# A four-layer graph network: edge tiles of 124 rows in place of 128

## Chip, cores and metric

The kernel runs as one program on one core of a Trainium2 chip. The metric is the time of one execution on the device, in microseconds (us); the profile gives the span from the first to the last instruction of one profiled execution.

## The reference

The input is a graph of 12,500 nodes with 96 features each and 212,500 directed edges (100,000 random pairs in both directions and a loop on each node), sorted by destination. Four layers follow one another; each gathers features by source node, forms a message per edge, sums the messages by destination and runs a two-step dense update, a residual and a layer norm:

```python
# layer 0
msg = relu(x[src] + edge_attr_32 @ We + be)
h = x + segment_sum(msg, dst);  h = relu(h @ W1 + b1) @ W2 + b2
x = layernorm(x + relu(batchnorm(h)))
# layer 1
h = gelu(x @ W_pre + b_pre);  msg = h[src] * edge_attr_96
z = x + segment_sum(msg, dst);  y = gelu(gelu(z @ W1 + b1) @ W2 + b2)
x = layernorm(x + (z + y))
# layer 2
h = segment_sum(x[src], dst) + (1 + eps) * x
x = layernorm(x + relu(batchnorm(relu(h @ W1 + b1) @ W2 + b2)))
# layer 3
e = relu(concat(x[src], x[dst]) @ Wm1 + bm1) @ Wm2 + bm2;  m = segment_sum(e * edge_attr_96, dst)
x = layernorm(x + (relu(concat(x, m) @ Wu1 + bu1) @ Wu2 + bu2))
```

Everything is float32.

## The kernel before

**Tiles.** The sorted edges are cut into groups of 512 (`GE = P * J`, with `P = 128` partitions and `J = 4` edges per partition); the host pads them to 416 groups (`G`), a multiple of the 8 buffers (`SLOTS`). Nodes are cut into 25 chunks (`NCH`) of 512 columns (`CB`). Because the edges are sorted by destination, the 512 edges of a group end in a window of under 64 neighbouring nodes (`WIN`), so the sum by destination is a product with a 0/1 matrix `hot` [128, 4 x 64] that says which window column each edge goes to.

**One group, layer by layer.** SyncE (SP) loads the group's source numbers (`idx`, L331) and its edge attributes (`attr`, L339 or L342). GpSimd (POOL) waits for `idx` and issues four indirect DMAs (L481), one for each `j`; each fetches 128 rows of 384 bytes (96 floats) from the layer's table in DRAM into `gat`. VectorE (DVE) builds `hot` (L848) and the message: layer 0 adds the attribute product (L548 on TensorE) and ScalarE (ACT) applies the relu (L752); layer 1 multiplies by the attributes (L983); layer 2 uses the rows as they are; layer 3 has TensorE add the destination part (L605) and the transposed gathered rows (L607) in PSUM, ACT applies the relu (L755), TensorE makes the second product (L548) and DVE multiplies by the attributes (L998). TensorE (PE) then sums by window (L541, four matmuls that show as eight) and DVE adds the 96 x 64 window to `aggT` (L859).

**Order.** Every engine has its own program; semaphores tie them. The buffer of group g is loaded again for group g + 8 once the window of g has been added (`window_added`; in layer 3 the `idx` load waits for `pre_ready` of TensorE). So POOL can run up to eight groups ahead of the sums. `laps` writes the loop out: it runs `2 * LAP` groups alone and then, after each `LAP = 16` groups, puts one node chunk's dense update between the groups. After the last group of a layer come the last chunk and, after layers 0 and 2, a batch norm and a pass over all 25 chunks that writes the next layer's table; POOL waits for the last store of a table (`stored`) before it gathers from it. If the host's edges did not fit the windows, a slow general path would run (`general`); with these edges it does not, at 512 or at 496 edges a group.

Of the kernel before, what the change touches and what calls it, by code (L numbers as in the profile page):

```python
# [26 lines left out]
P = 128  # L27
# [4 lines left out]
CB = P * J  # L32
# [5 lines left out]
STAGES = 6  # L38
PRIME = 2

# [50 lines left out]
def laps(eng, n_chunks, lap, lag):  # L91
# [30 lines left out]
def build(nc, a, n_nodes, n_groups):  # L122
# [4 lines left out]
    LAP = G // (NCH + 1)  # L127
    BEFORE = 2 * LAP + first_step(LAP) + 1
    assert CA * NCH == N and LAP * (NCH + 1) == G and LAP % (2 * SLOTS) == 0
    GP = G // 4  # L130

    with ExitStack() as ctx:
# [16 lines left out]
        gat = sb("gat", [P, SLOTS, J * D])  # L149
        attr = sb("attr", [P, SLOTS, GE])  # L150
        idx = sb("idx", [P, SLOTS, J], I32)
        drow = sb("drow", [P, ROWSLOTS, GE], I32)
        bwin = sb("bwin", [WIN, ROWSLOTS, D])
        raw = sb("raw", [P, 2, J * D])
        msg = sb("msg", [P, 2, J * D])
        hot = sb("hot", [P, 4, J * WIN])
        hotT = sb("hotT", [WIN, 2, GE])
        hid = sb("hid", [D + 1, 2, GE])
        rel = sb("rel", [P, G * J])
        first_bc = sb("first_bc", [P, G])  # L160
# [3 lines left out]
        nrm = sb("nrm", [P, 2, J * D])  # L164
        iota = sb("iota", [P, CB])
        part = sb("part", [P, 1])
        chunk0 = sb("chunk0", [P, NCH])
        ident = sb("ident", [P, P])
        bn = sb("bn", [D, NCH * 6])
        bnv = sb("bnv", [D, 8])  # L170
        st = sb("st", [P, 2, J * 6])
        mv = sb("mv", [P, 2, J * 2])
        vare = sb("vare", [P, 2, J])
        rstd = sb("rstd", [P, 2, J])
        neg_half = sb("neg_half", [P, J])
        eps_row = sb("eps_row", [P, J])
        lo = sb("lo", [P, 4])
        hi = sb("hi", [P, 4])
        span = sb("span", [P, 4])
        off = sb("off", [P, J])  # L180
        table_in = sb("table_in", [D, 1])
        root = sb("root", [P, J])
        guess = sb("guess", [P, J])
        better = sb("better", [P, J])
        w = sb("w", [P, WCOLS])
# [5 lines left out]
        dst_rows_tmp = attr[0:GP, 0:4, :].bitcast(I32)  # L191
        tabs = drow[:, :, :].rearrange("p s e -> p (s e)").bitcast(F32)[:, 0:4 * J * D]
        tabs = tabs.rearrange("p (b e) -> p b e", b=2)
        dst_cols_tmp = drow[:, :, :].rearrange("p s e -> p (s e)")[:, 0:G * J]
# [12 lines left out]
        ps = [ctx.enter_context(nc.psum_tensor(f"ps{i}", [P, 512], F32)) for i in range(8)]  # L207
# [14 lines left out]
        attr_loaded = [sem(f"attr_loaded{q}") for q in range(SLOTS)]  # L222
        gathered = [sem(f"gathered{q}") for q in range(SLOTS)]
# [98 lines left out]
        def _(sp):  # L322
            def load_indices(l, g, early=False):
# [7 lines left out]
                sp.dma_start(idx[:, q, :], a["src_cols"][:, bass.ds(g.value(J), J)]).then_inc(idx_loaded[q], 16)  # L331

            def load_attributes(l, g, early=False):
# [18 lines left out]
            sp.dma_start(w[:, 0:half], a["weights"][:, 0:half]).then_inc(stored[0], 16)  # L352
            sp.dma_start(w[:, half:WCOLS], a["weights"][:, half:WCOLS]).then_inc(stored[1], 16)
# [7 lines left out]
            sp.dma_start(first_bc[:, :], bounds_dram[0:1, :].to_broadcast([P, G])).then_inc(bounds_loaded, 16)  # L361
# [9 lines left out]
            def load_rows(g):  # L371
# [4 lines left out]
                sp.dma_start(drow[0:WIN, rs, :], a["dst_rows"][bass.ds(g.value(), 1), :].to_broadcast([WIN, GE])  # L376
# [9 lines left out]
            def store_chunk(l, c):  # L386
# [5 lines left out]
                for table, source in {  # L392
# [5 lines left out]
                    sp.dma_start(table.rearrange("(r j) d -> r (j d)", j=J)[bass.ds(c.value(P), P), :], source  # L398
                                 ).then_inc(stored[b], 16)

            for l in range(4):
                with sp.If(general == 0):

                    sp_lag = SLOTS + 3
                    for g, c, stage in laps(sp, NCH, LAP, sp_lag):
# [18 lines left out]
                with sp.Else():  # L424
# [7 lines left out]
                    with sp.Fori(0, G) as i:  # L432
# [26 lines left out]
        def _(pool):  # L459
# [14 lines left out]
            pool.affine_select(out=ident[:, :], in_=ident[:, :], pattern=[[-1, P]],  # L474
# [58 lines left out]
        def _(pe):  # L533
            def window_sums(l, g, lhs):
# [17 lines left out]
            def mlp_chunk(l, c, stage=None):  # L552
# [27 lines left out]
                if l == 1 and due(l, stage, 5):  # L580
# [3 lines left out]
                    for j in range(J):  # L584
                        mm = pe.transpose(ps[BACK[l]][0:D, j * P:(j + 1) * P], nrm[:, 0, j * D:(j + 1) * D],
# [6 lines left out]
            for l in range(4):  # L592
                lag = [1, 0, 0, 3][l]
                with pe.If(general == 0):
                    for s, c, stage in laps(pe, NCH, LAP, lag):
# [5 lines left out]
                        if l == 3 and g.within(G):  # L601
# [24 lines left out]
                with pe.Else():  # L626
                    with pe.Fori(0, G) as i:
# [5 lines left out]
                        if l == 3:  # L633
                            rows = 16 * slow_gathers[l]
                            pe.wait_ge(slow_gathered[l], g.value(rows, rows))
                            for j in range(J):
                                for half in range(2):
                                    mm = pe.matmul(ps[4][0:D, j * P:(j + 1) * P], gat[:, half, j * D:(j + 1) * D],
                                                   ident[:, :], start=(half == 0), stop=(half == 1))
# [5 lines left out]
                        with pe.Fori(0, NCH) as k:  # L645
                            pe.wait_ge(slow_hot, i * NCH + (k + (l * G * NCH + 1)))
                            for j in range(J):
                                mm = pe.matmul(ps[0][0:D, :], msg[:, 0, j * D:(j + 1) * D],
                                               hot_wide[:, j * CB:(j + 1) * CB], start=(j == 0), stop=(j == J - 1))
# [18 lines left out]
                def features_major(l, c):  # L668
                    if c.within(NCH):
# [4 lines left out]
                        for j in range(J):  # L674
                            mm = pe.transpose(ps[BACK[l] + b][0:D, j * P:(j + 1) * P],
# [4 lines left out]
                for s in steps(pe, NCH, STEP["table"], 2):  # L680
# [3 lines left out]
                    if c.within(NCH):  # L684
# [4 lines left out]
                        if l == 0:  # L689
                            mm = edge_product(hid[:, b, :], 4 + b, wt("Wpre", D + 1))  # L690
# [432 lines left out]
```

## Time and profile before

| | |
|---|---|
| median of 3 runs | 8758.88 us (8713.02 to 8963.78) |
| span of the profiled execution | 8790.9 us |
| POOL busy | 6459.8 us (73%) |
| TensorE matmul busy | 5327.6 us (61%) |
| VectorE busy | 2234.4 us (25%) |
| ScalarE busy | 872.3 us (10%) |
| mean granted TensorE clock | 0.931 |
| indirect DMAs | 6656 (1664 per layer) |

The span of the profiled execution stands 32 us above the median of the runs. Busy time does not count instructions that only wait, branch or set registers. A queue line (SPq, POOLq) is the engine's sequencer. "L481" is line 481 of the kernel.

### The profile page before, as it was taken

How to read it: one execution, taken by the hardware profiler on the slowest of the kernel's cores; microseconds unless marked ns; L12 is line 12 of the kernel's file. 1: busy time of each engine (PE TensorE's matmuls, PEld its weight loads, DVE VectorE, ACT ScalarE, POOL GpSimd, SP SyncE). 2: the span in 40 equal slices, each digit the busy share in tenths (PEclk: the TensorE clock that was granted, in tenths of full speed). 3: DMA queues.
4: the chain of work that ended last, by engine and by line, in shares of the span. 5: the costliest groups of instructions: out<-in, count | busy, mean ns of one | idle time of the engine just before them, and what ended most of it. 6: DMA issues, size and time to landing. Idle time of an engine off the chain costs nothing.

```text
span 8790.9 us, 107091 instructions
## 1 busy us (share of the span) xinstructions
PE 5327.6 (61%) x25678; PEld 4228.1 (48%) x25678; DVE 2234.4 (25%) x6695; ACT 872.3 (10%) x1434; POOL 6459.8 (73%) x6773
## 2 busy tenths in 40 slices
PE   6777777777333333333333333333359999999999
PEld 5666666666322222222222222222247777676776
DVE  2222222223222222222211111111142323323323
ACT  1111111112100000000000000000031111111111
POOL 7777777775677777777677777777757777767766
PEclk9999999999999999999999999999996858857867
DMA  3222222221333333333211111111124434434433
GB/s 85 55 54 55 55 55 54 55 55 48 80 78 83 80 81 79 80 79 80 65 40 40 40 40 40 40 40 40 40 80 106 114 93 111 114 92 114 112 95 97
DMA packets 680841, 624.50 MB, mean 71 GB/s; under 512 B 408744, under 2 KB 531369, under 8 KB 680585
## 3 DMA queue, kind: packets, MB, share of 16 engines
q0 software_dynamic: 212992, 327.58, 15.9%
q1 hardware_dynamic: 467793, 296.27, 12.4%
q8 instruction: 23, 0.38, 0.0%
q14 instruction: 33, 0.27, 0.0%
HBM read 598.60 MB, written 24.58 MB: 71 GB/s over the span
## 4 chain that ended last, share of the span: by engine, by line
POOL 63%; issue 23%; PE 10%; DVE 1%; DMA 1%; POOLq 0%; ACT 0%; SPq 0%; DVEq 0%; ACTq 0%
POOL gat L481 63%; PE ps L607 3%; PE ps L605 3%; PE ps L548 2%; PE ps L541 2%; DVE nrm L887 0%; PE ps L664 0%; DVE st L867 0%; DMA aggT<-in_xT 0%; POOLq L489 0%; PE ps L573 0%; DMA gat<-tab_a,idx 0%; POOLq L504 0%; PE ps L566 0%; DMA idx<-in_src_cols 0%
## 5 line engine op out<-in xcount | busy, mean ns | idle before, releaser
L541 PE MATMUL ps<-hot,msg 128*96 128x64 f32 x9984 | 1699.3, 344 | 1547.9 <-DVE msg L983 1094.2
L541 PEld LDWEIGHTS ps<-hot,msg 128*96 128x96 f32 x9984 | 1541.9, 252 | 1702.0 <-issue 1150.6
L481 POOL DMA_INDIRECT gat<-tab_a,idx x1664 | 1608.8, 967 | 595.8 <-issue 493.9
L481 POOL DMA_INDIRECT gat<-tab_h,idx x1664 | 1611.6, 969 | 517.1 <-issue 506.8
L481 POOL DMA_INDIRECT gat<-in_x,idx x1664 | 1598.5, 961 | 517.1 <-issue 505.6
L481 POOL DMA_INDIRECT gat<-tab_x,idx x1664 | 1576.0, 947 | 527.0 <-issue 506.8
L541 PE MATMUL ps<-hot,gat 128*96 128x64 f32 x3328 | 637.2, 373 | 1328.8 <-DMA gat<-tab_x,idx 1328.8
L541 PEld LDWEIGHTS ps<-hot,gat 128*96 128x96 f32 x3328 | 567.7, 275 | 1427.1 <-issue 1325.9
L859 DVE TENSOR_TENSOR aggT<-aggT,ps 96x64 f32 x1664 | 362.1, 218 | 2329.2 <-PE ps L541 2059.9
L548 PE MATMUL ps<-w,attr 33*128 33x96 f32 x3328 | 840.0, 431 | 29.6 <-issue 29.6
L548 PEld LDWEIGHTS ps<-w,attr 33*128 33x128 f32 x3328 | 740.1, 325 | 111.8 <-issue 66.0
L607 PEld LDWEIGHTS ps<-ident,gat 128*96 128x96 f32 x3328 | 503.5, 208 | 444.1 <-issue 444.1
L848 DVE TENSOR_TENSOR hot<-iota,rel 128x256 f32<-128x256 f32 x1664 | 700.2, 421 | 48.8 <-issue 25.1
L605 PE MATMUL ps<-hotT,bwin 64*96 64x512 f32 x832 | 595.6, 804 | 72.9 <-DMA gat<-tab_a,idx 51.9
L548 PE MATMUL ps<-w,hid 97*128 97x96 f32 x3528 | 618.0, 335 | 0.0
L607 PE MATMUL ps<-ident,gat 128*96 128x128 f32 x3328 | 615.9, 344 | 0.0
L548 PEld LDWEIGHTS ps<-w,hid 97*128 97x128 f32 x3528 | 598.1, 255 | 0.3
L998 DVE TENSOR_TENSOR msg<-ps,attr 128x384 f32<-128x384 f32 x416 | 231.7, 557 | 1231.3 <-PE ps L548 1208.0
L978 DVE TENSOR_TENSOR raw<-ps,gat 128x384 f32<-128x384 f32 x416 | 232.0, 558 | 1229.9 <-DMA gat<-in_x,idx 1180.4
L983 DVE TENSOR_TENSOR msg<-gat,attr 128x384 f32<-128x384 f32 x416 | 233.4, 561 | 1166.2 <-DMA gat<-tab_h,idx 1166.2
L728 ACT ACTIVATE buf_b<-ps,w 96x500 f32<-96x500 f32 (+1 forms) x100 | 67.8, 678 | 4003.3 <-PE ps L564 3867.6
L755 ACT ACTIVATE hid<-ps,w 96x512 f32<-96x512 f32 x416 | 284.6, 684 | 1621.2 <-PE ps L607 1618.4
(89 smaller groups left out, 2206.8 us busy)
## 6 DMA issues: line engine op xcount, KB each, us to landing
attr<-in_attr SPq DMA_DIRECT2D x832, 192.0 KB
drow<-in_dst_rows SPq DMA_DIRECT2D x416, 128.0 KB
idx<-in_src_cols SPq DMA_DIRECT2D x1664, 2.0 KB
gat<-in_x,idx POOLq DMA_INDIRECT x1664
attr<-in_attr0T SPq DMA_DIRECT2D x416, 64.0 KB
gat<-tab_h,idx POOLq DMA_INDIRECT x1664
gat<-tab_x,idx POOLq DMA_INDIRECT x1664
gat<-tab_a,idx POOLq DMA_INDIRECT x1664
```

The source lines that it names most:

```text
L481: pool.indirect_dma_start(out=gat[:, to, j * D:(j + 1) * D], out_offset=None, in_=table, in_offset=bass.IndirectOffsetOnAxis(ap=idx[:, ind ...
L541: mm = pe.matmul(ps[b][0:D, 0:WIN], lhs[:, j * D:(j + 1) * D], hot[:, g.slot(4), j * WIN:(j + 1) * WIN], start=(j == 0), stop=(j == J - 1))
L548: mm = pe.matmul(ps[bank][:, j * D:(j + 1) * D], lhs[:, j * P:(j + 1) * P], weights, start=True, stop=True)
L605: pe.matmul(ps[4 + b][0:D, :], bwin[:, rs, :], hotT[:, b, :], start=True, stop=False)
L607: mm = pe.matmul(ps[4 + b][0:D, j * P:(j + 1) * P], gat[:, g.slot(SLOTS), j * D:(j + 1) * D], ident[:, :], start=False, stop=(j == J - 1))
L728: act.activation(hidden_t[:, 0:size], ps[MM1[l]][0:D, 0:size], f1, bias=wt(f"b1_{l}" if l < 3 else "bu1")).then_inc(t_ready, 1)
L755: act.activation(hid[0:D, b, :], ps[4 + b][0:D, :], ACT.Relu, bias=wt("bm1")).then_inc(hid_ready, 1)
L848: dve.tensor_tensor(hot[:, g.slot(4), :].rearrange("p (j w) -> p j w", j=J), iota[:, 0:WIN].unsqueeze(1).to_broadcast([P, J, WIN]), rel[:, ...
L859: dve.tensor_tensor(window, window, ps[g.slot(2)][0:D, 0:WIN], ALU.add).then_inc(window_added, 1)
L978: dve.tensor_tensor(raw[:, b, :], ps[2 + b][:, 0:J * D], gat[:, q, :], ALU.add).then_inc(raw_ready, 1)
L983: dve.tensor_tensor(msg[:, b, :], gat[:, q, :], attr[:, q, 0:J * D], ALU.mult).then_inc(msg_ready, 1)
L998: dve.tensor_tensor(msg[:, b, :], ps[2 + b][:, 0:J * D], attr[:, q, 0:J * D], ALU.mult).then_inc(msg_ready, 1)
```

## The change

The edge tile gets 124 partitions (`P = 124`) and a group 496 edges, so there are 432 groups. Buffers keep 128 partitions (`LANES`), node chunks keep 512 columns. An indirect DMA fetches 124 rows. The attributes of layers 1 and 3, which one DMA of 128 rows loaded, come in two DMAs of 112 rows (`EVEN`) and 12 rows, with a semaphore for each, and VectorE waits for both. The weights are loaded with 112 rows in place of 128 (97 of them are used). The `idx` load has 124 rows; the attributes of layer 0 and the destination rows of layer 3 keep 32 and 64 rows and are 496 columns wide. Matmuls over edges use 124 rows or columns. `laps` runs 48 groups (`PRE`) before its first node chunk in place of 32, and one chunk after each 16 groups as before. The slow general path and the remaining functions get the same replacements of 128 by `LANES` or `P`.

```diff
@@ -24,19 +24,22 @@
 ACT = mybir.ActivationFunctionType
 AX = mybir.AxisListType
 
-P = 128
+LANES = 128
+P = 124
 D = 96
 DE = 32
 J = 4
 GE = P * J
-CB = P * J
+CB = LANES * J
 WIN = 64
 STEP = dict(norm=3, back=3, new_x=3, table=4, rows=5)
 SLOTS = 8
 ROWSLOTS = 4
 EPS = 1e-5
 STAGES = 6
+LAP_GROUPS = 16
 PRIME = 2
+EVEN = 112
 
 
 _BLOCKS = [("Wpre", D), ("Wm2", D), ("We", D), ("Wm1a", D), ("Wm1b", D), ("W1_0", D), ("W1_1", D),
...
@@ -99,14 +102,14 @@
 
     for s in range(lag):
         yield Step(s), None, None
-    with eng.Fori(0, 2 * lap // SLOTS) as i:
+    with eng.Fori(0, before // SLOTS) as i:
         for s in range(SLOTS):
             yield Step(lag + s, i, SLOTS), None, None
     with eng.Fori(0, n_chunks - 2) as i:
         for s in range(lap):
-            yield Step(lag + 2 * lap + s, i, lap), *chunk(s, Step(0, i, 1))
+            yield Step(lag + before + s, i, lap), *chunk(s, Step(0, i, 1))
     for s in range(lap + lag):
-        yield Step(n_chunks * lap + lag + s), *chunk(s, Step(n_chunks - 2))
+        yield Step(before + (n_chunks - 2) * lap + lag + s), *chunk(s, Step(n_chunks - 2))
 
 
 def first_step(lap):
...
@@ -124,9 +127,10 @@
     NCH = -(-N // CB)
     CA = N // NCH
     NP = NCH * CB
-    LAP = G // (NCH + 1)
-    BEFORE = 2 * LAP + first_step(LAP) + 1
-    assert CA * NCH == N and LAP * (NCH + 1) == G and LAP % (2 * SLOTS) == 0
+    LAP = LAP_GROUPS
+    PRE = G - (NCH - 1) * LAP
+    BEFORE = PRE + first_step(LAP) + 1
+    assert CA * NCH == N and LAP % (2 * SLOTS) == 0 and PRE % SLOTS == 0 and PRE >= 2 * LAP and G % 4 == 0 and G <= 4 * LANES
     GP = G // 4
 
     with ExitStack() as ctx:
...
@@ -336,11 +341,13 @@
 
                     sp.wait_ge(window_added, g.value(1, l * G + 1))
                 if l == 0:
-                    sp.dma_start(attr[0:DE, q, :], a["attr0T"][:, bass.ds(g.value(GE), GE)]
+                    sp.dma_start(attr[0:DE, q, 0:GE], a["attr0T"][:, bass.ds(g.value(GE), GE)]
                                  ).then_inc(attr_loaded[q], 16)
                 else:
-                    sp.dma_start(attr[:, q, 0:J * D], a["attr96"][bass.ds(g.value(P), P), :]
+                    sp.dma_start(attr[0:EVEN, q, 0:J * D], a["attr96"][bass.ds(g.value(P), EVEN), :]
                                  ).then_inc(attr_loaded[q], 16)
+                    sp.dma_start(attr[EVEN:P, q, 0:J * D], a["attr96"][bass.ds(g.value(P, EVEN), P - EVEN), :]
+                                 ).then_inc(attr_rest_loaded[q], 16)
 
             sp.dma_start(dst_rows_tmp, a["dst_groups"]).then_inc(dst_loaded, 16)
             sp.dma_start(dst_cols_tmp, a["dst_cols"]).then_inc(dst_loaded, 16)
...
@@ -349,8 +356,8 @@
                 load_indices(0, Step(g), True)
 
             half = WCOLS // 2
-            sp.dma_start(w[:, 0:half], a["weights"][:, 0:half]).then_inc(stored[0], 16)
-            sp.dma_start(w[:, half:WCOLS], a["weights"][:, half:WCOLS]).then_inc(stored[1], 16)
+            sp.dma_start(w[0:EVEN, 0:half], a["weights"][0:EVEN, 0:half]).then_inc(stored[0], 16)
+            sp.dma_start(w[0:EVEN, half:WCOLS], a["weights"][0:EVEN, half:WCOLS]).then_inc(stored[1], 16)
 
             sp.wait_ge(bounds_found, 2)
             sp.dma_start(bounds_dram[0:1, :].rearrange("a (p k) -> (a p) k", k=4), lo[0:GP, :]
...
@@ -479,8 +486,8 @@
 
                 for j in range(J):
                     pool.indirect_dma_start(
-                        out=gat[:, to, j * D:(j + 1) * D], out_offset=None, in_=table,
-                        in_offset=bass.IndirectOffsetOnAxis(ap=idx[:, indices, j:j + 1], axis=0),
+                        out=gat[0:P, to, j * D:(j + 1) * D], out_offset=None, in_=table,
+                        in_offset=bass.IndirectOffsetOnAxis(ap=idx[0:P, indices, j:j + 1], axis=0),
                     ).then_inc(done, 16)
 
             def gather_group(l, table, g):
...
@@ -538,14 +545,14 @@
 
                 pe.wait_ge(window_added, g.value(1, l * G + SLOTS - 1))
                 for j in range(J):
-                    mm = pe.matmul(ps[b][0:D, 0:WIN], lhs[:, j * D:(j + 1) * D],
-                                   hot[:, g.slot(4), j * WIN:(j + 1) * WIN], start=(j == 0), stop=(j == J - 1))
+                    mm = pe.matmul(ps[b][0:D, 0:WIN], lhs[0:P, j * D:(j + 1) * D],
+                                   hot[0:P, g.slot(4), j * WIN:(j + 1) * WIN], start=(j == 0), stop=(j == J - 1))
                 mm.then_inc(seg_done, 1)
 
-            def edge_product(lhs, bank, weights):
+            def edge_product(lhs, bank, weights, rows=P):
 
                 for j in range(J):
-                    mm = pe.matmul(ps[bank][:, j * D:(j + 1) * D], lhs[:, j * P:(j + 1) * P], weights,
+                    mm = pe.matmul(ps[bank][0:rows, j * D:(j + 1) * D], lhs[:, j * rows:(j + 1) * rows], weights,
                                    start=True, stop=True)
                 return mm
 
...
@@ -602,10 +609,10 @@
                             b, rs = g.slot(2), g.slot(ROWSLOTS)
                             pe.wait_ge(gathered[g.slot(SLOTS)], slot_value(g, l, 16 * J))
                             pe.wait_ge(hotT_ready, g.value(1, 1))
-                            pe.matmul(ps[4 + b][0:D, :], bwin[:, rs, :], hotT[:, b, :], start=True, stop=False)
+                            pe.matmul(ps[4 + b][0:D, 0:GE], bwin[:, rs, :], hotT[:, b, 0:GE], start=True, stop=False)
                             for j in range(J):
                                 mm = pe.matmul(ps[4 + b][0:D, j * P:(j + 1) * P],
-                                               gat[:, g.slot(SLOTS), j * D:(j + 1) * D], ident[:, :],
+                                               gat[0:P, g.slot(SLOTS), j * D:(j + 1) * D], ident[0:P, 0:P],
                                                start=False, stop=(j == J - 1))
                             mm.then_inc(pre_ready, 1)
                         g = s.back(2)
...
                             if l == 1:
                                 dve.wait_ge(gathered[q], slot_value(s, l, 16 * J))
                                 dve.wait_ge(attr_loaded[q], slot_value(s, n_attr[l], 16))
-                                dve.tensor_tensor(msg[:, b, :], gat[:, q, :], attr[:, q, 0:J * D],
+                                dve.wait_ge(attr_rest_loaded[q], slot_value(s, n_attr[l] - 1, 16))
+                                dve.tensor_tensor(msg[0:P, b, :], gat[0:P, q, :], attr[0:P, q, 0:J * D],
                                                   ALU.mult).then_inc(msg_ready, 1)
...
```

## Rows read from the trace of the kernel before

**Rows 1.** The page: span, busy time of each engine, chain that ended last.

```profile
span 8790.9 us, 107091 instructions
PE 5327.6 (61%) x25678; PEld 4228.1 (48%) x25678; DVE 2234.4 (25%) x6695; ACT 872.3 (10%) x1434; POOL 6459.8 (73%) x6773
POOL 63%; issue 23%; PE 10%; DVE 1%; DMA 1%; POOLq 0%; ACT 0%; SPq 0%; DVEq 0%; ACTq 0%
```

**Rows 2.** Line L481: durations in ns, first and last start, what POOL waited for.

```profile
L481 POOL DMA_INDIRECT gat<-in_x,idx x1664: 938/944/2475, 11.1 to 2117.5; - x185
L481 POOL DMA_INDIRECT gat<-tab_h,idx x1664: 940/944/1685, 2234.4 to 4351.8; - x185
L481 POOL DMA_INDIRECT gat<-tab_x,idx x1664: 940/944/1197, 4373.0 to 6454.8; - x185
L481 POOL DMA_INDIRECT gat<-tab_a,idx x1664: 938/944/1454, 6561.7 to 8755.8; - x185
  issue: 2013.0, 6597
  DMA idx<-in_src_cols: 144.0, 59
```

**Rows 3.** The page: DMA queues (packets, MB, time as share of 16 engines).

```profile
q0 software_dynamic: 212992, 327.58, 15.9%
q1 hardware_dynamic: 467793, 296.27, 12.4%
```

**Rows 4.** Timeline in layer 1: start us, length us, engine, line, tiles [idle before].

```profile
3499.43 0.94 POOL L481 DMA_INDIRECT gat<-tab_h,idx  x1 [0.30 <-issue]
3500.37 1.53 PE L541 MATMUL ps<-hot,msg 128*96 128x64 f32 x8 [3.57 <-DVE msg L983]
3501.01 0.33 SPq L331 DMA_DIRECT2D idx<-in_src_cols  x1
...
3509.50 0.56 DVE L983 TENSOR_TENSOR msg<-gat,attr 128x384 f32<-128x384 f32 x1 [3.56 <-DMA gat<-tab_h,idx]
3509.56 1.31 POOL L481 DMA_INDIRECT gat<-tab_h,idx  x1 [0.30 <-issue]
```

**Rows 5.** Windows inside layers 0, 1, 2 and 3: busy us of each engine, clock.

```profile
core 0: us, PE busy (x) PEld busy (x) DVE busy (x) ACT busy (x) POOL busy (x), PEclk, DMA share, GB/s
100.00:2100.00 2000.00, 1465.02 (x6428) 1258.44 (x6427) 462.67 (x1211) 237.29 (x441) 1518.07 (x1581) 1.00 0.23 55
2300.00:4300.00 2000.00, 726.08 (x3420) 580.30 (x3420) 550.95 (x1639) 122.01 (x161) 1521.24 (x1572) 1.00 0.32 80
4400.00:6400.00 2000.00, 698.26 (x3291) 563.49 (x3290) 239.77 (x823) 30.98 (x46) 1513.06 (x1599) 1.00 0.18 40
...
6600.00:8750.00 2150.00, 2078.42 (x10822) 1528.53 (x10820) 717.59 (x2069) 313.92 (x477) 1574.45 (x1629) 0.73 0.40 106
```

**Rows 6.** Layer 3, a stretch at full and one at half clock.

```profile
7308.00:7318.00 10.00, 10.00 (x73) 7.44 (x73) 4.72 (x12) 1.66 (x3) 7.70 (x8) 1.00 0.49 143
7800.00:7813.00 13.00, 13.00 (x51) 9.65 (x51) 3.07 (x8) 1.37 (x2) 7.26 (x8) 0.50 0.30 80
```

**Rows 7.** Timeline in these stretches: L605 of two consecutive groups, and L541.

```profile
7312.60 1.10 PE L605 MATMUL ps<-hotT,bwin 64*96 64x512 f32 x2
7316.19 1.10 PE L605 MATMUL ps<-hotT,bwin 64*96 64x512 f32 x2
...
7803.43 2.02 PE L605 MATMUL ps<-hotT,bwin 64*96 64x512 f32 x2
7808.84 1.43 PE L541 MATMUL ps<-hot,msg 128*96 128x64 f32 x8
7810.20 2.02 PE L605 MATMUL ps<-hotT,bwin 64*96 64x512 f32 x2
```

**Rows 8.** Waits of SP's queue over the whole span: total us, times, longest.

```profile
SPq L331 <- DVE aggT L859: 5002.6, 1224, 22.9
```

**Rows 9.** Timeline at the start: loads into 128 and into 1 partition.

```profile
18.21 0.35 SPq L361 DMA_DIRECT2D first_bc<-bounds_dram  x1
18.61 0.28 SPq L362 DMA_DIRECT2D buf_a<-bounds_dram  x1
```

**Rows 10.** Chain at the end of layer 0: start us, length us, what.

```profile
2117.50 4.50 DMA gat<-in_x,idx
```

More of the change, by code:

```diff
@@ L88, in steps, with laps @@
         yield Step(s)
-def laps(eng, n_chunks, lap, lag):
+def laps(eng, n_chunks, lap, lag, before):
     first = first_step(lap)
@@ L148, in build @@
         aggT = sb("aggT", [D, NP + WIN])
[L149 to L152, printed above, removed]
+        gat = sb("gat", [LANES, SLOTS, J * D])
+        attr = sb("attr", [LANES, SLOTS, CB])
+        idx = sb("idx", [LANES, SLOTS, J], I32)
+        drow = sb("drow", [LANES, ROWSLOTS, CB], I32)
         bwin = sb("bwin", [WIN, ROWSLOTS, D])
[L154 to L160, printed above, removed]
+        raw = sb("raw", [LANES, 2, J * D])
+        msg = sb("msg", [LANES, 2, J * D])
+        hot = sb("hot", [LANES, 4, J * WIN])
+        hotT = sb("hotT", [WIN, 2, CB])
+        hid = sb("hid", [D + 1, 2, CB])
+        rel = sb("rel", [LANES, G * J])
+        first_bc = sb("first_bc", [LANES, G])
         first_i = sb("first_i", [1, G + 1], I32)
@@ L163, in build @@
         buf_b = sb("buf_b", [D, 2, CB])
[L164 to L168, printed above, removed]
+        nrm = sb("nrm", [LANES, 2, J * D])
+        iota = sb("iota", [LANES, CB])
+        part = sb("part", [LANES, 1])
+        chunk0 = sb("chunk0", [LANES, NCH])
+        ident = sb("ident", [LANES, LANES])
         bn = sb("bn", [D, NCH * 6])
         bnv = sb("bnv", [D, 8])
[L171 to L180, printed above, removed]
+        st = sb("st", [LANES, 2, J * 6])
+        mv = sb("mv", [LANES, 2, J * 2])
+        vare = sb("vare", [LANES, 2, J])
+        rstd = sb("rstd", [LANES, 2, J])
+        neg_half = sb("neg_half", [LANES, J])
+        eps_row = sb("eps_row", [LANES, J])
+        lo = sb("lo", [LANES, 4])
+        hi = sb("hi", [LANES, 4])
+        span = sb("span", [LANES, 4])
+        off = sb("off", [LANES, J])
         table_in = sb("table_in", [D, 1])
[L182 to L185, printed above, removed]
+        root = sb("root", [LANES, J])
+        guess = sb("guess", [LANES, J])
+        better = sb("better", [LANES, J])
+        w = sb("w", [LANES, WCOLS])
         def wt(name, rows=D):
@@ L206, in build @@
         MM1, MM2, TR, BACK = [4, 4, 4, 6], [5, 5, 5, 7], [0, 6, 0, 6], [2, 7, 2, None]
-        ps = [ctx.enter_context(nc.psum_tensor(f"ps{i}", [P, 512], F32)) for i in range(8)]
+        ps = [ctx.enter_context(nc.psum_tensor(f"ps{i}", [LANES, 512], F32)) for i in range(8)]
         weights_loaded = sem("weights_loaded")
@@ L222, in build @@
         attr_loaded = [sem(f"attr_loaded{q}") for q in range(SLOTS)]
+        attr_rest_loaded = [sem(f"attr_rest_loaded{q}") for q in range(SLOTS)]
         gathered = [sem(f"gathered{q}") for q in range(SLOTS)]
@@ L404, in _ @@
                     sp_lag = SLOTS + 3
-                    for g, c, stage in laps(sp, NCH, LAP, sp_lag):
+                    for g, c, stage in laps(sp, NCH, LAP, sp_lag, PRE):
                         early = l == 0 and g.i is None and g.const < SLOTS
@@ L473, in _ @@
             pool.wait_ge(pool_consts, 8)
-            pool.affine_select(out=ident[:, :], in_=ident[:, :], pattern=[[-1, P]],
+            pool.affine_select(out=ident[:, :], in_=ident[:, :], pattern=[[-1, LANES]],
                                compare_op=ALU.not_equal, fill=1.0, base=0,
@@ L594, in _ @@
                 with pe.If(general == 0):
-                    for s, c, stage in laps(pe, NCH, LAP, lag):
+                    for s, c, stage in laps(pe, NCH, LAP, lag, PRE):
                         if l == 0 and s.within(G):
@@ L637, in _ @@
                                 for half in range(2):
-                                    mm = pe.matmul(ps[4][0:D, j * P:(j + 1) * P], gat[:, half, j * D:(j + 1) * D],
-                                                   ident[:, :], start=(half == 0), stop=(half == 1))
+                                    mm = pe.matmul(ps[4][0:D, j * P:(j + 1) * P], gat[0:P, half, j * D:(j + 1) * D],
+                                                   ident[0:P, 0:P], start=(half == 0), stop=(half == 1))
                             mm.then_inc(slow_pre, 1)
@@ L747, in _ @@
                     else:
-                        for g, c, stage in laps(act, NCH, LAP, 1 if l == 0 else 2):
+                        for g, c, stage in laps(act, NCH, LAP, 1 if l == 0 else 2, PRE):
                             b = g.slot(2)
@@ L970, in _ @@
                 with dve.If(general == 0):
-                    for s, c, stage in laps(dve, NCH, LAP, lag):
+                    for s, c, stage in laps(dve, NCH, LAP, lag, PRE):
                         if s.within(G):
```

73 lines of the change are left out of this document (37 added, 36 removed).

## The prediction

> **What bounds the kernel now.** I read the page's busy times and its chain of the last work first. POOL is busy for 6459.8 of 8790.9 us, and the chain is 63% POOL and 23% "issue" [rows 1]. The view of the gather line says what that is: 1664 indirect DMAs a layer, each 944 ns in the median, with 2013.0 us of idle time ahead of 6597 of them, so 305 ns each, that nothing in the profile explains (dispatch), and 144.0 us of waiting for index loads in all [rows 2]. The same rows give the pace. In layer 0 it is (2117.5 - 11.1) / 1663 = 1.267 us per DMA, in layer 1 1.273, in layer 2 1.252, in layer 3 1.319 [rows 2]. The mean of the first three, 1.264, is 944 ns of work, 305 ns of gap and 15 ns of stretch: where VectorE runs a two-input operation beside it, one DMA takes 1.31 us [rows 4]. The four stretches last 2106.4, 2117.4, 2081.8 and 2194.1 us, 8499.7 in all; the other 291.2 us of the span (start, tails, batch norms, table passes) lie outside them [rows 2].
>
> In layers 0 to 2 nothing else is near the bound. A group takes 4 x 1.264 = 5.06 us, of which TensorE is busy 1465.02/2000, so 3.71 us, in layer 0, and 1.8 us in layers 1 and 2; VectorE is busy at most 28% [rows 5]. Layer 3 is different: TensorE is busy 2078 of 2150 us at a mean granted clock of 0.73 [rows 5], a mixture of the levels 2.4 and 1.2 GHz. With continuous matmuls a group takes 7316.19 - 7312.60 = 3.59 us at 2.4 GHz and 7810.20 - 7803.43 = 6.77 us at 1.2 GHz [rows 6, 7]. A mean of 0.73 is 54% of the time at half. Of 2194 us that is 1185 us with 1185/6.77 = 175 groups; the other 1009 us carry 241 groups, 4.19 us each, between TensorE's 3.59 and POOL's 5.06. So layer 3 is bound by TensorE half of the time and by POOL in the rest.
>
> **The count of DMAs.** 432 groups in place of 416 make 1728 indirect DMAs a layer, +3.85%. With 1727 intervals and today's 1.264 us, layers 0 to 2 would take 3 x 1727 x 1.264 = 6549 us, 243 more than now (6305.6). This is the certain cost. To pay for it the instruction has to fall by 1.264 x (1 - 1663/1727) = 47 ns; with layer 3's share (below) by 60 ns.
>
> **The price of one indirect DMA.** What the change wants to alter is how many DMA engines an instruction serves. The queue of the gathers holds 212,992 packets, 32 per DMA, and 327.58 MB, 49,216 bytes per DMA [rows 3]: 128 x 384 = 49,152 bytes of data and 64 bytes more, which fits 16 data packets of eight rows and 16 packets of 4 bytes, one of each for each engine. After it, four engines get 31 rows each. The trace has no indirect DMA with another count, so the split of the 944 ns is unknown. If all of it were work per engine, four engines would take 944/4 = 236 ns. If none were, it would stay at 944, or fall to 944 x 124/128 = 914 if it is work per row. If the rows are written in turns of sixteen, one for each engine, 31 turns in place of 8 could raise it to 3658 ns. I take thirds, since nothing favours one of them: 315 ns per engine (19.7 each), 315 ns per row, 314 ns fixed. That gives 79 + 305 + 315 = 699 ns, and a pace of 699 + 305 + 15 = 1.019 us. The size, 245 ns less, is a choice between bounds and not a reading; the sign rests on the packets, of which half are the 4-byte ones that exist per engine and not per row.
>
> A packet count of eight rows per engine [rows 3] agrees with a rule of the Trainium skill (DMA: Bandwidth & Descriptors, "Why a DMA increments its semaphore by 16 and not by 1"): a DMA runs on the largest number of engines up to 16 that divides the row counts of both sides, which for 124 is 4. The same section says that a DMA of this queue has all 16 engines post their completion whatever its shape. By that rule the 4-byte packets would stay 16; this speaks against a part of the gain and is the first rival.
>
> **Layers 0 to 2.** 3 x 1727 x 1.019 = 5279 us, against 6305.6: -1027. A group then takes 4.08 us. TensorE's 3.71 us in layer 0 still fit, with 0.37 to spare; this is the cover that ends first, and a pace under 0.93 us per DMA earns nothing more in layer 0. The eight matmuls of L541 take 1.53 us in layer 1 although the granted clock is 1.00 there [rows 4, 5]; in layer 3 they take 1.43 us at a grant of 0.50 [rows 6, 7], so I expect no further loss from a lower grant in layer 0.
>
> **Layer 3.** TensorE's work per group falls by about 1.5% (L605 and L607 stream 496 columns in place of 512; L548 and L541 stream the same), so 6.67 us at half clock. In the full-clock stretches a group takes between 3.59 and 4.08; I take 3.9. With the same 54% at half: 432 / (0.54/6.67 + 0.46/3.9) = 2169 us; with 60% at half, if denser work lowers the grant, 2247. I take 2210, +16. If POOL gains nothing: 432 / (0.54/6.67 + 0.46/4.19) = 2266, +72.
>
> **The transfers.** A row costs the queue 0.159 x 16 x 8790.9 / 106,496 = 210 ns per data packet, 26 ns a row (the 4-byte packets counted as nothing) [rows 3]. Thirty-one rows on one engine last 0.81 us in place of 0.21. Four DMAs of a group on four different quartets load each engine 0.81 us in 4.08; the loads beside them 12.4% over the span. So no engine fills up, and the 0.6 us later landing is hidden by the eight buffers; it shows only at the four ends of a layer, where the last gather lands 4.50 us after its start [rows 10]: +2 us in all, taken into the rounding.
>
> **SP's queue.** 864 more loads (of 12 rows), and some for the 16 further groups a layer, cost 0.33 us each [rows 4] on a queue that waits 5002.6 us for VectorE [rows 8]; in layer 3 its load grows from about 1.6 to 2.0 us per group of at least 3.59. Behind it wait the index loads, which POOL needs, but seven groups later. For loads on fewer engines than 16 the nearest row is one partition at 0.28 us against 0.35 for 128 [rows 9]: between -0.07 and, if the sequencer has to fill in, some tenths; I take 0. If this cover were gone, POOL would wait 0.33 us per group, 285 us over layers 1 and 3. **VectorE** waits for one more semaphore in these layers; behind the wait stand the message and the window sum. The 12 rows are issued right after the 112 and land groups ahead of use: 0. **The schedule of the chunks** moves by 16 groups at the start; the last chunk in the loop begins six groups before the end as before (group 426 of 432, 410 of 416): 0. The weights' load has 16 rows fewer: 0.
>
> **Sum.** 5279 + 2210 + 291 = 7780 us for the profiled execution, -11.5%; the median of the runs is 0.9964 of its span, so **7752 us**.
>
> **Rivals.** *(a) The sixteen completions stay.* Only the data half of the price per engine falls: 12 x 9.85 = 118 ns, and 10 for the rows, so 816 ns and a pace of 1.136. 5886 + 2230 + 291 = 8407, 8377 as a median (-4.4%). The rule above speaks for it; the rows cannot tell.
> *(b) POOL has no price per engine.* Constant: 6549 + 2266 + 291 = 9106, 9073 as a median, +3.6%. Per row: 914 ns, pace 1.234, 6393 + 2266 + 291 = 8950, 8918 as a median, +1.8%. For it: the 944 ns are the same in every layer, whatever the table. This is the case on the other side; it decides as soon as the instruction falls by less than 60 ns.
> *(c) Turns.* If each turn writes a row for each of the engines served, 31 turns cost 31/8 of what 8 did. With a third in the turns: 629 + 1219 = 1848 ns, a pace of 2.17, 6908 x 2.17 + 291 = 15,280, 15,230 as a median. The forecast's gain of 245 ns, less the 60 that pay for the groups, is undone once each of the 23 further turns costs over 8 ns. Nothing in the trace speaks for or against it.
> *(d) The price is mostly per engine.* At 540 ns (pace 0.86) layer 0 is bound by TensorE, 432 x 3.71 = 1603, layers 1 and 2 take 2 x 1727 x 0.86 = 2970, layer 3 2170: 7034, 7009 as a median, -20%.
> *(e) Something else takes the bound*, above all TensorE in layer 0 and the index loads: POOL is faster and waits. Some 8400 to 9000.
>
> **Chances.** Forecast 0.42; (a) 0.16; (b) 0.17, of it 0.06 per row; (c) 0.13; (d) 0.08; (e) 0.04. A difference of under 2% is about what this measurement can't tell from none. Faster by over 2%: 0.42 + 0.16 + 0.08 and a little of (e), less what of (a) is small: 0.65. Within 2%: 0.09. Slower: 0.26, half of it (c). The range runs from 7000, which takes in (d), to 9130, which takes in (b), and leaves out (c), 0.13, and a gain beyond (d).
>
> **What would show it.** The gather line: a median of about 700 ns and a first-to-last stretch of 1760 us in layers 0 to 2. The queue of the gathers: 8 packets per DMA if the completions follow the engines (55,296 in all), 20 if they do not. Layer 3 hardly shorter, at a mean clock near 0.7. A median of 914 to 944 ns would mean (b), one over it (c). The forecast is wrong in its size if the split is not in thirds, and in its layers if POOL shows waits for index loads well over 144 us.

## The result: 11,421.5 us, 30% slower, and the profile after

The changed kernel takes 11,421.5 us (11,420.61 to 11,436.89, 3 runs) against 8758.88: a ratio of 1.303, 95% interval 1.292 to 1.314. The forecast of 7752 us had the wrong sign, and the time lies outside its range of 7000 to 9130.

The page of the kernel after, its span, busy times, gather queue and the chain that ended last:

```profile
span 11419.5 us, 113990 instructions
PE 5946.2 (52%) x26606; PEld 4681.6 (41%) x26606; DVE 2323.6 (20%) x6887; ACT 885.7 (8%) x1466; POOL 9085.1 (80%) x7029
...
q0 software_dynamic: 442368, 339.85, 14.4%
...
POOL 76%; issue 21%; PE 1%; DVE 1%; DMA 1%; POOLq 0%; ACT 0%; SPq 0%; DVEq 0%; ACTq 0%
```

The gather line of the kernel after (L488; L481 before), to be read beside [rows 2]. The three figures behind the count are the shortest, the median and the longest duration in ns:

```profile
L488 POOL DMA_INDIRECT gat<-in_x,idx x1728: 1286/1290/2861, 17.9 to 2800.6; - x192
L488 POOL DMA_INDIRECT gat<-tab_h,idx x1728: 1286/1290/1995, 2918.3 to 5709.9; - x192
L488 POOL DMA_INDIRECT gat<-tab_x,idx x1728: 1286/1290/1522, 5731.3 to 8488.2; - x192
L488 POOL DMA_INDIRECT gat<-tab_a,idx x1728: 1286/1290/1673, 8595.2 to 11383.8; - x192
...
  issue: 2119.4, 6908
  DMA idx<-in_src_cols: 40.8, 4
```

One number has moved: an indirect DMA occupies POOL for 1290 ns in the median, not 944. The gap of dispatch is the same, 2119.4 / 6908 = 307 ns. POOL is still the bound: it and its dispatch are 97% of the chain, and it waits 40.8 us for index loads. The four stretches last 2782.7, 2791.6, 2756.9 and 2788.6 us, 11,119.8 in all; they were 8499.7 [rows 2]. Outside them lie 299.7 us, 8.5 more than before. The 2620 us more in the stretches divide so: the 256 further DMAs at the old mean pace of 8499.7 / 6652 = 1.278 us are 327 us; 346 ns more on each of 6908 intervals are 2390; and 97 come back, nearly all in layer 3, where TensorE used to hold POOL up.

Layer 3 shows that. The window of its stretch in the kernel after (columns as in [rows 5]):

```profile
8595.00:11384.00 2789.00, 2639.91 (x11380) 1936.93 (x11381) 773.27 (x2155) 323.92 (x500) 2262.57 (x1728) 0.59 0.35 85
```

TensorE is busy 95% of it at a mean granted clock of 0.59, yet POOL waited only once there for an index load, for 10.0 us. At POOL's new pace a group takes 6.46 us. TensorE's group took 3.59 us at full clock and 6.77 at half clock [rows 6, 7], so at a mixture of the two it keeps up.

The queue row holds a clue, if it is divided out. 442,368 / 6912 = 64 packets per DMA, where [rows 3] had 32, although there is less to move. And 339.85 MB / 6912 = 49,168 bytes. The rows need 124 x 384 = 47,616 bytes, and sixteen closing entries of 4 bytes (one per engine, as in the kernel before) another 64. The 1488 bytes that are left are 12 x 31 x 4. That is what comes out if each of the **twelve engines that carry no row gets 31 entries of 4 bytes**, as many as each of the four has rows. The row gives totals only, so this split is a reading; the queues of the experiments put it to the test with other row counts.

### The profile page after: what moved, and what is told of

Its sections match the earlier page's. It is cut to its first block, busy times and chain, and to the rows that moved or that the text cites. A ratio compares the mean times of both kernels' runs of the same rounds, so it can differ in the third digit from the quotient of the medians.

```text
span 11419.5 us, 113990 instructions
## 1 busy us (share of the span) xinstructions
PE 5946.2 (52%) x26606; PEld 4681.6 (41%) x26606; DVE 2323.6 (20%) x6887; ACT 885.7 (8%) x1466; POOL 9085.1 (80%) x7029
## 3 DMA queue, kind: packets, MB, share of 16 engines
q0 software_dynamic: 442368, 339.85, 14.4%
## 4 chain that ended last, share of the span: by engine, by line
POOL 76%; issue 21%; PE 1%; DVE 1%; DMA 1%; POOLq 0%; ACT 0%; SPq 0%; DVEq 0%; ACTq 0%
POOL gat L488 76%; DVE nrm L894 0%; PE ps L671 0%; DVE st L874 0%; DMA aggT<-in_xT 0%; POOLq L496 0%; PE ps L555 0%; POOLq L511 0%; PE ps L548 0%; PE ps L612 0%; PE ps L614 0%; DMA drow<-in_dst_cols 0%; PE ps L682 0%; DVE mv L879 0%; PE ps L580 0%
## 5 line engine op out<-in xcount | busy, mean ns | idle before, releaser
L548 PE MATMUL ps<-hot,msg 124*96 124x64 f32 x10368 | 1856.9, 357 | 2768.3 <-DVE msg L991 1704.5
L548 PEld LDWEIGHTS ps<-hot,msg 124*96 124x96 f32 x10368 | 1693.3, 265 | 2935.8 <-issue 1749.4
L488 POOL DMA_INDIRECT gat<-tab_h,idx x1728 | 2266.7, 1312 | 536.6 <-issue 526.1
L488 POOL DMA_INDIRECT gat<-tab_a,idx x1728 | 2263.6, 1310 | 536.2 <-issue 526.2
L488 POOL DMA_INDIRECT gat<-in_x,idx x1728 | 2257.9, 1307 | 541.2 <-issue 540.9
L488 POOL DMA_INDIRECT gat<-tab_x,idx x1728 | 2231.9, 1292 | 546.3 <-issue 526.2
L548 PE MATMUL ps<-hot,gat 124*96 124x64 f32 x3456 | 661.6, 373 | 1979.5 <-DMA gat<-tab_x,idx 1979.5
L555 PE MATMUL ps<-w,attr 33*124 33x96 f32 x3456 | 849.3, 425 | 34.8 <-issue 34.8
L612 PE MATMUL ps<-hotT,bwin 64*96 64x496 f32 x864 | 749.3, 964 | 137.8 <-DMA gat<-tab_a,idx 129.1
L555 PEld LDWEIGHTS ps<-w,attr 33*124 33x124 f32 x3456 | 745.3, 318 | 118.9 <-issue 71.2
L614 PE MATMUL ps<-ident,gat 124*96 124x124 f32 x3456 | 760.5, 392 | 0.0
L555 PE MATMUL ps<-w,hid 97*124 97x96 f32 (+1 forms) x3656 | 750.9, 379 | 0.0
L855 DVE TENSOR_TENSOR hot<-iota,rel 124x256 f32<-124x256 f32 x1728 | 727.3, 421 | 51.9 <-issue 27.4
L555 PEld LDWEIGHTS ps<-w,hid 97*124 97x124 f32 (+1 forms) x3656 | 731.6, 298 | 0.3
```

Of the source, the lines that this page charges most:

```text
L488: pool.indirect_dma_start(out=gat[0:P, to, j * D:(j + 1) * D], out_offset=None, in_=table, in_offset=bass.IndirectOffsetOnAxis(ap=idx[0:P, ...
L548: mm = pe.matmul(ps[b][0:D, 0:WIN], lhs[0:P, j * D:(j + 1) * D], hot[0:P, g.slot(4), j * WIN:(j + 1) * WIN], start=(j == 0), stop=(j == J ...
L555: mm = pe.matmul(ps[bank][0:rows, j * D:(j + 1) * D], lhs[:, j * rows:(j + 1) * rows], weights, start=True, stop=True)
L612: pe.matmul(ps[4 + b][0:D, 0:GE], bwin[:, rs, :], hotT[:, b, 0:GE], start=True, stop=False)
L614: mm = pe.matmul(ps[4 + b][0:D, j * P:(j + 1) * P], gat[0:P, g.slot(SLOTS), j * D:(j + 1) * D], ident[0:P, 0:P], start=False, stop=(j == J ...
L855: dve.tensor_tensor(hot[0:P, g.slot(4), :].rearrange("p (j w) -> p j w", j=J), iota[0:P, 0:WIN].unsqueeze(1).to_broadcast([P, J, WIN]), re ...
```

## The experiments

The first four runs below shared a chip with the kernel before, whose median there was 8828 us (13 runs); the next four shared one where it took 8763 us, the last two one where it took 8840 (one run each). The first experiment was run ten times, every other one once. Their evidence is the median duration of 1664 and more gathers in each layer, which repeats from chip to chip: 1290 ns at 124 rows, 944 at 128 and 996 at 126, wherever they occur. An experiment that fetches less than its tile holds also clears `gat` once at the start, so that what is not fetched is zero (lines not shown).

I call "turns theory" the first reading of the result: an indirect DMA costs 824 ns and 15 ns for each row that one engine gets, through 944 ns at 8 rows and 1290 at 31.

**The rest of the change alone.**

```diff
-P = 124
+P = 128
```

> The changed kernel with its row count set back to 128 (416 groups): what is left of the change are the attribute loads in two parts (112 and 16 rows) and the weights' load of 112 rows. Turns theory (an indirect DMA costs 824 ns plus 15 ns for each row that one engine gets: 944 ns at 8 rows, 1290 ns at 31): gather median 944 ns, time as before, 8760 us within 1%. Rival (the split loads or their extra wait cost something by themselves): gather still 944 ns but a time above 8850 us.

Measured: 8845.4 us, ratio 1.003 (0.9998 to 1.0061) against the kernel before on the same chip, and the gather at 944 ns:

```profile
L488 POOL DMA_INDIRECT gat<-in_x,idx x1664: 938/944/2636, 11.6 to 2121.9; - x185
```

The split loads, their extra wait and the shorter weights' load cost at most 0.6%, and perhaps nothing.

**The 124 rows alone**, in the kernel before.

```diff
-out=gat[:, to, j * D:(j + 1) * D], ...
-ap=idx[:, indices, j:j + 1]
+out=gat[0:124, to, j * D:(j + 1) * D], ...
+ap=idx[0:124, indices, j:j + 1]
```

> The kernel before, 416 groups of 512, with one part of the change alone: the indirect DMAs fetch 124 rows. It leaves out the last 4 rows of every gather (they stay zero). Turns theory and the rival of a slower path for fewer than 16 engines: gather median 1290 ns, pace about 1.61 us, span about 1663 x 4 x 1.61 + 291 = 11,000 us. Rival (the slow gathers come from something else of the change, such as 124-row index loads or the two-part loads): 944 ns and 8760 us.

Measured: 10,965 us, and a median of 1290 ns in every layer:

```profile
L485 POOL DMA_INDIRECT gat<-in_x,idx x1664: 1286/1290/1746, 11.3 to 2684.6; - x185
L485 POOL DMA_INDIRECT gat<-tab_h,idx x1664: 1286/1290/1872, 2801.2 to 5484.2; - x185
L485 POOL DMA_INDIRECT gat<-tab_x,idx x1664: 1286/1290/1537, 5505.1 to 8159.9; - x185
L485 POOL DMA_INDIRECT gat<-tab_a,idx x1664: 1286/1290/1742, 8266.3 to 10933.0; - x185
```

This one edit brings 2137 us over the 8828 of its chip, four fifths of the 2663 that the whole change brought on its own chip. The whole change took 456 us more than this run, of which 256 more DMAs at some 1.6 us are 412.

**The whole change, gathering 112 of its 124 rows.** Its edit is that of the run above, made in the kernel after with 112 in place of 124.

> The changed kernel in full, 432 groups of 496, but the indirect DMAs fetch 112 rows, which 16 engines share, 7 each. It leaves out 12 of 124 rows of every gather (they stay zero). Turns theory: 824 + 7 x 15 = 929 ns, pace 1.25 us, span 1727 x 4 x 1.25 + 291 = 8,930 us or a little more. Rival of the slower path: 944 ns, as 16 engines are served. Rival that the rest of the change is slow: stays near 1290 ns and 11,400 us.

Measured: 9156 us. Its gather lines in layers 0 and 3, and the window of layer 3 (columns as in [rows 5]):

```profile
L492 POOL DMA_INDIRECT gat<-in_x,idx x1728: 930/937/2310, 17.1 to 2195.5; - x192
...
L492 POOL DMA_INDIRECT gat<-tab_a,idx x1728: 928/937/1362, 6799.4 to 9108.6; - x192
...
6799.00:9109.00 2310.00, 2242.68 (x11288) 1649.53 (x11289) 749.30 (x2143) 320.45 (x495) 1637.17 (x1728) 0.69 0.40 98
```

With 16 engines back, the 432 groups cost 4% and not 30%. The median is 937 ns, between the 929 of the turns theory and the 944 of its rival: 15 ns per row is too steep here. The time is 226 us above the 8930 expected, and most of that is layer 3. The expectation gave it POOL's pace, 2159 us; it took 2309, with TensorE busy 97% of the stretch.

**120 rows: fifteen engines, eight rows each.** In the kernel after, `P = 124` becomes `P = 120`.

> The changed kernel with 120 rows (448 groups of 480): 15 engines, 8 rows each. Turns theory: 824 + 8 x 15 = 944 ns, pace 1.265 us, span 1791 x 4 x 1.265 + 291 = 9,350 us. Rival (a slower path whenever fewer than 16 engines are served): 1290 ns, pace 1.61, 11,830 us. Rival (price per packet, 32 packets 944 ns, 64 packets 1290 ns): by the packets that the queue then shows, at 10.8 ns each.

Measured: 9713 us. The gather line:

```profile
L488 POOL DMA_INDIRECT gat<-in_x,idx x1792: 979/986/2455, 12.9 to 2358.5; - x200
```

All three expectations missed. The median of 986 ns is 42 over the 944 of eight rows on 16 engines and far from 1290; the price per packet gives 944 as well, since this queue too has 32 packets per DMA (229,376 / 7168). So serving fewer than 16 engines has a surcharge, but a small one. From 120 to 124 rows the instruction grows by 304 ns, while the rows of one engine go from 8 to 31.

I then fitted a new theory (the "packet theory"), with a price for each packet beyond an engine's first, set it against a straight line in the rows of one engine, and gave every layer its own row count.

**Four row counts in one kernel.**

```diff
+ROWS, WIDTH = [16, 64, 121, 119], [96, 96, 96, 96]
...
-def gather(table, to, indices, done):
+def gather(l, table, to, indices, done):
+    n, wide = ROWS[l], WIDTH[l]
...
-out=gat[:, to, j * D:(j + 1) * D], ...
-ap=idx[:, indices, j:j + 1]
+out=gat[0:n, to, j * D:(j + 1) * D], ...
+ap=idx[0:n, indices, j:j + 1]
```

The later mixed runs differ from this one in the four counts alone.

> The kernel before, with another number of rows per indirect DMA in each layer: 16, 64, 121 and 119 in layers 0 to 3 (16, 16, 11 and 7 engines, with 1, 4, 11 and 17 rows each). It leaves out the remaining rows of each gather (they stay zero). Packet theory, fitted to 112, 120, 124 and 128 rows: 888 ns, plus 7 per row of one engine, plus 42 if fewer than 16 engines are served, plus 71 for every further packet of an engine (an engine's packet holds at most 11 rows of 384 bytes): medians 895, 916, 1007, 1120 ns. Rival, a straight line in the rows of one engine for fewer than 16 engines (880 + 13.2 per row, through 120 and 124 rows) and 888 + 7 per row for 16: 895, 916, 1026, 1105. First theory (824 + 15 per row of one engine): 839, 884, 989, 1079.

```profile
L487 POOL DMA_INDIRECT gat<-in_x,idx x1664: 842/847/1918, 11.0 to 1956.7; - x185
L487 POOL DMA_INDIRECT gat<-tab_h,idx x1664: 899/903/1672, 2070.0 to 4109.9; - x185
L487 POOL DMA_INDIRECT gat<-tab_x,idx x1664: 1002/1013/1253, 4132.0 to 6323.3; - x185
L487 POOL DMA_INDIRECT gat<-tab_a,idx x1664: 1082/1093/1599, 6429.7 to 8865.1; - x185
...
q0 software_dynamic: 239616, 206.28, 11.2%
```

The tables name the layers, 0 to 3 from the top. Sixteen rows cost 847 ns, nearly as much as 128: **most of the instruction is fixed.** Both theories had 895 ns there, 48 too much, and 916 for 64 rows, which took 903. The 121 and 119 rows lie at 1013 and 1093 ns; the packet theory had 1007 and 1120, the line 1026 and 1105, so this run does not decide between them. It does end the turns theory in its first form (839, 884, 989 and 1079). Fewer rows (119) cost more than more rows (121).

> The kernel before with 125, 122, 95 and 126 rows per indirect DMA in layers 0 to 3 (5, 2, 5 and 14 engines, with 25, 61, 19 and 9 rows each; 3, 6, 2 and 1 packets per engine). It leaves out the remaining rows of each gather. Packet theory: medians 1247, 1712, 1134, 993 ns. Straight line: 1210, 1685, 1131, 999. First theory: 1199, 1739, 1109, 959.

```profile
L487 POOL DMA_INDIRECT gat<-in_x,idx x1664: 1205/1209/2230, 11.3 to 2539.5; - x185
L487 POOL DMA_INDIRECT gat<-tab_h,idx x1664: 1662/1667/2182, 2656.1 to 5961.7; - x185
L487 POOL DMA_INDIRECT gat<-tab_x,idx x1664: 1125/1129/1409, 5983.0 to 8369.3; - x185
L487 POOL DMA_INDIRECT gat<-tab_a,idx x1664: 992/996/1470, 8474.5 to 10742.9; - x185
```

The medians are 1209, 1667, 1129 and 996 ns. The straight line (1210, 1685, 1131, 999) is right within 18 ns, the packet theory is off by 38 and 45 on the first two. 95 rows on five engines cost 133 ns more than 126 on fourteen.

**Narrower rows, so fewer packets for the same 31 rows.**

```diff
+ROWS, WIDTH = [124, 124, 128, 128], [48, 24, 48, 96]
...
+    n, wide = ROWS[l], WIDTH[l]
+    table = table.rearrange("n (t d) -> (n t) d", d=wide)
...
+out=gat[0:n, to, j * D:j * D + wide], ...
```

> The kernel before with narrower table rows: the tables are read as rows of 48 floats (layers 0 and 2) or 24 floats (layer 1), 96 in layer 3, by 124, 124, 128 and 128 rows per indirect DMA. It leaves out the rest of each row and fetches other values than the reference. 124 rows keep 4 engines with 31 rows each, while an engine's packet can hold 22 rows of 192 bytes or 43 of 96: 2 packets, then 1, in place of 3. Packet theory: medians 1218, 1147, 944, 944 ns. Rival (only the rows of one engine count, however they are packed, or the bytes do not matter): 1290, 1290, 944, 944. Rival (bytes on one engine set it, since the writer waits for the transfers): it would fall with the bytes in layer 2 against layer 3 too.

```profile
L488 POOL DMA_INDIRECT gat<-in_x,idx x1664: 1286/1290/2068, 11.1 to 2663.8; - x185
L488 POOL DMA_INDIRECT gat<-tab_h,idx x1664: 1286/1290/1736, 2780.1 to 5498.5; - x185
L488 POOL DMA_INDIRECT gat<-tab_x,idx x1664: 940/944/1211, 5518.9 to 7600.1; - x185
L488 POOL DMA_INDIRECT gat<-tab_a,idx x1664: 938/944/1421, 7706.7 to 9866.7; - x185
...
q0 software_dynamic: 239616, 187.49, 13.4%
```

The medians are 1290, 1290, 944 and 944 ns. The packets did fall: 239,616 / 1664 = 144 for one DMA of each layer, and the packets per engine of the expectation, with the 16 closing ones, give 48 + 32 + 32 + 32, where 31 full rows on an engine made 64. With half and a quarter of the bytes, and with fewer packets, the instruction stays as it was. This ends the packet theory and any price of bytes. It also speaks against the idea that POOL waits for the transfers.

**126 rows, in full.**

```diff
-P = 124
+P = 126
```

> The changed kernel with 126 rows (424 groups of 504; 14 engines with 9 rows each in one packet, attributes in 112 and 14 rows). Packet theory: gather median 993 ns, pace about 1.315 us, span 1695 x 4 x 1.315 + 291 = 9,210 us. First theory: 959 ns, 8,980 us. Both slower than before (8,759 to 8,828).

Measured: 9315.8 us, 6.3% over the 8763 of its chip, and a median of 996 ns:

```profile
L488 POOL DMA_INDIRECT gat<-in_x,idx x1696: 992/996/2206, 26.7 to 2262.3; - x189
```

The time is 106 us above the packet theory's; as in the run with 112 rows, layer 3 took more than POOL's pace (2300 us against 2229). This is a third count that does not divide by 16, and it is slower too, by more than the 1.9% of its further groups.

**One, two, three and four engines, 31 rows on each.**

> The kernel before with 31, 62, 93 and 124 rows per indirect DMA in layers 0 to 3: 1, 2, 3 and 4 engines, always 31 rows on each engine that is served. It leaves out the remaining rows of each gather. Turns theory, now a straight line in the rows of one engine (about 882 + 13 per row for fewer than 16 engines): 1290 ns in all four layers. Rival, a price per row in all: 31 rows are far cheaper than 124, below 1000 ns. Rival, a price per engine served: a step from layer to layer, as 245 ns for 12 engines would be 20 each, so some 1230 in layer 0.

```profile
L487 POOL DMA_INDIRECT gat<-in_x,idx x1664: 1262/1267/1702, 11.1 to 2639.4; - x185
L487 POOL DMA_INDIRECT gat<-tab_h,idx x1664: 1265/1275/1997, 2755.0 to 5406.8; - x185
L487 POOL DMA_INDIRECT gat<-tab_x,idx x1664: 1276/1286/1460, 5427.0 to 8071.9; - x185
L487 POOL DMA_INDIRECT gat<-tab_a,idx x1664: 1286/1290/1790, 8177.6 to 10848.2; - x185
...
q0 software_dynamic: 425984, 209.65, 10.6%
```

Thirty-one rows in all take 1267 ns, 124 take 1290, so the expected 1290 in all four layers was up to 23 too much. Neither the rows fetched nor the engines served set the price (together 4 to 11 ns for each further engine with its 31 rows): the rows that one engine gets do.

The queue of this run tests the reading of the 4-byte entries. 209.65 MB / 1664 = 125,992 bytes for one DMA of each layer; 310 rows are 119,040, the closing entries 4 x 64 = 256. The other 6696 bytes are 31 x 4 x (15 + 14 + 13 + 12), for the 15, 14, 13 and 12 engines without a row.

**Few rows on 13 and 11 engines.**

> The kernel before with 13, 52, 104 and 88 rows per indirect DMA in layers 0 to 3: 13, 13, 13 and 11 engines with 1, 4, 8 and 8 rows each. It leaves out the remaining rows of each gather. Turns theory (the line of 16 engines, 847, 903, 944 at 1, 4, 8 rows, plus 42 for fewer than 16 engines): 889, 945, 986, 986 ns. Rival, no surcharge for fewer than 16 engines (the 986 ns of 120 rows have another cause): 847, 903, 944, 944.

```profile
L487 POOL DMA_INDIRECT gat<-in_x,idx x1664: 877/881/2102, 11.2 to 2011.2; - x185
L487 POOL DMA_INDIRECT gat<-tab_h,idx x1664: 925/929/1670, 2125.8 to 4281.1; - x185
L487 POOL DMA_INDIRECT gat<-tab_x,idx x1664: 978/982/1076, 4302.9 to 6443.4; - x185
L487 POOL DMA_INDIRECT gat<-tab_a,idx x1664: 978/982/1432, 6549.0 to 8871.7; - x185
```

The medians are 881, 929, 982 and 982 ns, against 847, 903, 944 and 944 for 16 engines with as many rows each. That is a surcharge of 26 to 38 ns, and it is the same for 13 and for 11 engines: 104 and 88 rows, eight on each engine, cost the same.

Together:

| rows | engines x rows each | median ns |
|---|---|---|
| 16, 64, 112, 128 | 16 x 1, 4, 7, 8 | 847, 903, 937, 944 |
| 13, 52 | 13 x 1, 4 | 881, 929 |
| 88, 104, 120 | 11, 13, 15 x 8 | 982, 982, 986 |
| 126, 121 | 14 x 9, 11 x 11 | 996, 1013 |
| 119, 95 | 7 x 17, 5 x 19 | 1093, 1129 |
| 125 | 5 x 25 | 1209 |
| 31, 62, 93, 124 | 1, 2, 3, 4 x 31 | 1267, 1275, 1286, 1290 |
| 122 | 2 x 61 | 1667 |

With fewer than 16 engines, from 8 rows per engine to 61, this is 879 + 13 x (rows on one engine) within some 20 ns. The queue suggests what the rows are paid for. The bytes of every one of these runs come out if all sixteen engines get as many entries as the fullest has rows, the idle ones 4 bytes each. The simplest reading of both is that POOL writes the entries in turns, one for each of the sixteen engines, and pays by the turn. The traces show the bytes and the price; that the one is the reason of the other is not shown.

## Why the prediction was wrong

**The reading of the bound was right.** POOL's gathers set the pace before, and set it after.

**The count of DMAs was right.** +3.85% at today's pace was put at 243 us for layers 0 to 2. In the run that gathers 112 rows, with the whole rest of the change, the stretches of these layers grew by 229 us over [rows 2], at an instruction 7 ns shorter (36 us).

**The step that failed is the price of one indirect DMA, 699 ns.** It took a third of the 944 ns as a price per engine served, since nothing favoured another split, and rested the sign on the packets, half of which exist per engine. Measured, serving 1, 2, 3 or 4 engines with equal rows makes 23 ns of difference. There was no third to save. Rival (b), no price per engine, was right in that, and had no term that rises. The price per row in all, also a third, is as absent: 31 and 124 rows differ by 23 ns. The fixed part, put at 314 ns, is over 800. And leaving the sixteen engines costs some 40 ns by itself. The instruction took 1290 ns in place of 699. The packets were forecast at 8 or 20 per DMA and were 64: 31 rows did not fit one packet, and the engines without a row got packets too. But a count of packets is no price of the instruction that writes them: at 124 rows of 96, 48 or 24 floats the instruction takes the same 1290 ns, with fewer packets where the rows are narrower.

**Rival (c), turns, named the quantity that the price follows, with its term mis-sized.** It had 39 ns per turn, 1848 ns and 15,230 us; measured from 8 to 31 turns are 346 ns, 15 per turn, of which some 40 in all belong to leaving sixteen engines. Its point of decision, 8 ns per turn, set the turns against the forecast's gain of 245 ns, and that gain did not exist: without it the kernel is slower at any price of a turn, even at none. It had a chance of 0.13, with the words that nothing in the trace spoke for or against it, and the range left it out. A price of a turn between 0 and 39 ns puts every time from the 9073 us of the constant price in (b) to 15,230 in reach. The prediction priced only the two ends of that stretch, and its range ended where the stretch begins.

**Rival (a): the rule held, the price did not.** The Trainium skill (DMA: Bandwidth & Descriptors, "Why a DMA increments its semaphore by 16 and not by 1") has all 16 engines post their completion on this path, whatever the transfer's shape. The bytes agree, with 64 per DMA in 4-byte entries beyond the rows and the entries of the idle engines. The same section's count of engines, the largest number up to 16 that divides the rows of both sides, agrees with the bytes as well: they come out with four engines for 124 rows, fifteen for 120 and two for 122. But (a) still took 118 ns off for the data half of the price per engine, and the runs with one to four engines show no such price.

**Layer 3** was to take 2210 us, bound by TensorE for over half of the time. It took 2789 us, since POOL became slower than TensorE. That step fell with the price. The nearest test of its own model is the run that gathers 112 rows, at nearly the old pace of POOL: the model's case without a gain had 2266 us at an unchanged mean clock of 0.73, and the run took 2309 at 0.69. So layer 3 pays more for the 16 further groups than the model gave, and the lower grant goes with it. (Redone, the model's sums are 2172, 2244 and 2265 us where the prediction has 2169, 2247 and 2266, which changes nothing.)

**The terms put at nothing.** SP's further loads and the second wait of VectorE cost at most 0.6% in the run with 128 rows, as forecast near nothing. The later start of the chunks was tried by no run alone. The time outside the four stretches grew by 8.5 us against a forecast of none.

## To carry to other kernels

An indirect DMA on GpSimd here costs about 840 ns (880 with fewer than 16 engines) plus 13 for each row that the fullest engine gets, and 305 ns of dispatch. Give it 128 rows, or another multiple of 16, and avoid a large count whose largest divisor up to 16 is small: 124 = 4 x 31 took 1290 ns and 122 = 2 x 61 took 1667, where 128 = 16 x 8 took 944. To weaken such a bound, cut the number of instructions, not the rows in each. When a price can't be split by any row of the trace, take the spread of its splits into the range; equal thirds are not a reading. And where two ends of a price are named, price what lies between them too.

## What was not expected

- By the bytes of the queue, the twelve engines without a row get one 4-byte entry for each row of an engine that has some, and a DMA of 124 rows makes 64 packets where one of 128 makes 32.
- Eleven rows of 384 bytes on one engine still went in one packet: in the first mixed run, the queue has 239,616 / 1664 = 144 packets for one DMA of each layer, which is 32 + 32 + 32 + 48, the 48 for 17 rows on an engine.
- 16 rows cost 847 ns, 128 rows 944: eight times the rows for 11% more.
- SP issues the index load of 124 rows faster than that of 128, in 260 ns in the median against 337 (L331 of the kernel before). The line of the kernel after:

```profile
L336 SPq DMA_DIRECT2D idx<-in_src_cols x1728: 249/260/8545, 2.3 to 11339.3; - x192
```
